# First eight cross projections in two rounded passes over split weights, and six attention biases added by VectorE

## The edit

The first eight cross projections (kinds k, q and v) are computed as the rounded source, unscaled, times weights that carry the scale and stand in two rounded parts: ScalarE writes scale x weight rounded (pair_hi), VectorE writes the rest (pair_lo), and TensorE makes one rounded pass over each, four matmuls to a chunk. Three pairs of buffers lie over the space of the later query halves. Three chunks are split at the end of the attention phase, five within the cross phase. The last four projections (kind x) stay as they were. From the seventh attention projection on, the one-hot matmul is left out; the bias rows are loaded to all partitions, and VectorE adds them while it takes the result out, in place of ScalarE's copy. Weight slots of the first eight cross chunks come free with the split and not with the projection. A few semaphores of GpSimd are merged, and the times of key units and of the source's rounding are moved.

```diff
+FIRST_ADDED, ADDED_RUN = 6, 3
...
+NSPLIT, NPAIR = 8, 3
...
-    wait(sp, k.projected, c - NW + 1)
+    if NA <= c - NW < NA + NSPLIT:
+        sp.wait_ge(k.w_lo_done, c - NW - NA + 1)
+    else:
+        wait(sp, k.projected, c - NW + 1)
     sp.dma_start(k.w[c % NW][:], k.d_w[c]).then_inc(k.w_loaded[c % NW], 16)
+
+
+class WeightSplits:
+
+
+    def __init__(self, k):
+        self.k = k
+
+    def split_hi(self, act, c):
+        k = self.k
+        slot, n = (NA + c) % NW, (NA + c) // NW + 1
+        act.wait_ge(k.w_loaded[slot], 16 * n)
+        if c == 0:
+            act.wait_ge(k.scales_done, 1)
+        if c >= NPAIR:
+            act.wait_ge(k.projected, NA + c - NPAIR + 1)
+        if c == NPAIR - 1:
+            act.wait_ge(k.values_made, NQUAD)
+        scale = k.in_scale[:, X_SOURCE[X_CHUNKS[c][0]], :]
+        for kc in range(KC):
+            ins = act.activation(k.pair_hi[c % NPAIR][:, kc, :], k.w[slot][:, kc, :], ACT.Copy, scale=scale[:, kc:kc + 1])
+        ins.then_inc(k.w_hi_done, 1)
+
+    def split_lo(self, dve, c):
+        k = self.k
+        slot = (NA + c) % NW
+        dve.wait_ge(k.w_hi_done, c + 1)
+        scale = k.in_scale[:, X_SOURCE[X_CHUNKS[c][0]], :]
+        for kc in range(KC):
+            ins = dve.scalar_tensor_tensor(k.pair_lo[c % NPAIR][:, kc, :], k.w[slot][:, kc, :], scale[:, kc:kc + 1],
+                                           k.pair_hi[c % NPAIR][:, kc, :].bitcast(F32), ALU.mult, ALU.subtract)
+        ins.then_inc(k.w_lo_done, 1)
 
 
...
-A_VALUES = 1.27
+A_VALUES, A_VALUES_ADDED = 1.27, 1.46
...
+A_BIAS_LOADS = (3.65, 6.5)
+A_WEIGHT_SPLITS = (13.4, 14.4, 15.4)
...
-    steps = [(-3, "turn_x", 0), (A_SCALES, "scales", 0)] + [(time, name, n) for name, times in A_CONTEXT.items() for n, time in enumerate(times)]
+    steps = [(at + lag, name, c) for c, at in enumerate(A_WEIGHT_SPLITS) for name, lag in (("w_hi", 0.0), ("w_lo", 0.1))]
...
-                    sp.wait_ge(b_zeroed, 1)
+                    sp.wait_ge(pool_made, B_ZEROED)
                     for row in (0, LO_ROW):
                         sp.dma_start(b_raw[row:row + NA, :], k.d_attn_b).then_inc(b_loaded, 16)
+                if step == "bias_rows":
+                    c = FIRST_ADDED + ADDED_RUN * n
+                    sp.dma_start(k.bias_rows[:, ADDED_RUN * n:ADDED_RUN * (n + 1), :].rearrange("p c n -> p (c n)"),
+                                 k.d_attn_b[c:c + ADDED_RUN, :].rearrange("(o c) n -> o (c n)", o=1).to_broadcast([T2, ADDED_RUN * CH])).then_inc(rows_loaded[n], 16)
...
+                if step == "w_hi":
+                    splits.split_hi(act, n)
...
-                if step == "copy":
+                if step == "copy" and n < FIRST_ADDED:
                     i = rope_n(n)
...
-                if step == "values":
+                if step == "values" and n < FIRST_ADDED:
                     act.wait_ge(k.projected, n + 1)
...
+                        if i == 3:
+                            ins.then_inc(k.scales_done, 1)
...
+                if step in ("copy", "values") and n >= FIRST_ADDED:
+                    dve.wait_ge(rows_loaded[(n - FIRST_ADDED) // ADDED_RUN], 16)
+                    dve.wait_ge(k.projected, n + 1)
+                    bias = k.bias_rows[:, n - FIRST_ADDED, :]
+                    if step == "copy":
+                        i = rope_n(n)
+                        wait(dve, tok_done, i - 1)
+                        dve.tensor_tensor(biased[i % 2], k.pj[n % 2], bias, ALU.add).then_inc(biased_done, 1)
+                    else:
+                        wait(dve, mixed, n // 3 - 1)
+                        dve.tensor_tensor(k.v[n // 3 % 2][:].rearrange("p h e -> p (h e)"), k.pj[n % 2], bias, ALU.add).then_inc(v_done, 1)
...
+                if step == "w_lo":
+                    splits.split_lo(dve, n)
...
                     for kc in range(KC):
-                        pe.matmul(k.pj[n % 2], xT[:, kc, :], k.w[n % NW][:, kc, :], start=kc == 0, stop=False)
+                        ins = pe.matmul(k.pj[n % 2], xT[:, kc, :], k.w[n % NW][:, kc, :], start=kc == 0, stop=n >= FIRST_ADDED and kc == KC - 1)
+                    if n >= FIRST_ADDED:
+                        ins.then_inc(k.projected, 1)
+                        continue
...
                     pe.matmul(k.pj[n % 2], k.hot[:, n:n + 1].to_broadcast([HOT, T2]), b_r, start=False, stop=True).then_inc(k.projected, 1)
...
-X_SOURCE_LAGS = {"source": -7.26, "source_q": -2.6, "source_s": -0.76}
+X_SOURCE_LAGS = {"source": -7.26, "source_q": -2.4, "source_s": -0.76}
...
+X_SPLIT_FIRST, X_WEIGHT_SPLITS = len(A_WEIGHT_SPLITS), {"w_hi": -1.6, "w_lo": -1.3}
 X_UNIT_LAGS = {"k_project": -0.07, "k_square": 0.81, "k_sums": 1.76}
-X_UNIT_PARTS = ((8, -11.79, -2.68), (16, -1.66, 10.53))
+X_UNIT_PARTS = ((8, -11.79, -2.68), (7, -1.66, 1.9), (9, 2.7, 10.53))
...
+    steps += [(c + lag, name, c) for c in range(X_SPLIT_FIRST, NSPLIT) for name, lag in X_WEIGHT_SPLITS.items()]
...
-        xq = sb("xq", [128, 4, KC, T2])
+        xq_r, xq = sb("xq_r", [128, 3, KC, T2], F32R), sb("xq", [128, KC, T2])
...
-                    act.wait_ge(xq_rounded, n + 1)
-                    for kc in range(KC):
-                        ins = act.mul(xq[:, i, kc, :], xq[:, i, kc, :], k.in_scale[:, i, kc:kc + 1])
-                    ins.then_inc(xq_done, 1)
+                    if sources[n] == "x":
+                        act.wait_ge(xq_rounded, n + 1)
+                        for kc in range(KC):
+                            ins = act.mul(xq[:, kc, :], xq[:, kc, :], k.in_scale[:, i, kc:kc + 1])
+                        ins.then_inc(xq_done, 1)
...
+                if step == "w_hi":
+                    splits.split_hi(act, n)
...
-                    quantise(dve, link, xq[:, X_SOURCE[sources[n]]], xy[:, n], xw[:], xm[:]).then_inc(xq_rounded, 1)
+                    quantise(dve, link, xq[:] if sources[n] == "x" else xq_r[:, n], xy[:, n], xw[:], xm[:]).then_inc(xq_rounded, 1)
...
+                if step == "w_lo":
+                    splits.split_lo(dve, n)
...
                 if step == "project":
                     kind, j = X_CHUNKS[n]
-                    pe.wait_ge(xq_done, sources.index(kind) + 1)
-                    weights_there(pe, k, NA + n)
+                    if kind == "x":
+                        pe.wait_ge(xq_done, 1)
+                        weights_there(pe, k, NA + n)
+                    else:
+                        pe.wait_ge(xq_rounded, sources.index(kind) + 1)
+                        pe.wait_ge(k.w_lo_done, n + 1)
                     if n >= 2:
 
                         old = n - 2
@@ -970,9 +1050,13 @@
                             pe.wait_ge(v_done, value_n[old] + 1)
                         else:
                             pe.wait_ge(tok_done, norm_n[old] + 1)
-                    for kc in range(KC):
-                        ins = pe.matmul(k.pj[n % 2], xq[:, X_SOURCE[kind], kc, :], k.w[(NA + n) % NW][:, kc, :],
-                                        start=kc == 0, stop=kc == KC - 1)
+                    if kind == "x":
+                        terms = [(xq[:, kc, :], k.w[(NA + n) % NW][:, kc, :]) for kc in range(KC)]
+                    else:
+                        source = xq_r[:, sources.index(kind)]
+                        terms = [(source[:, kc, :], w[n % NPAIR][:, kc, :]) for w in (k.pair_hi, k.pair_lo) for kc in range(KC)]
+                    for i, (x, w) in enumerate(terms):
+                        ins = pe.matmul(k.pj[n % 2], x, w, start=i == 0, stop=i == len(terms) - 1)
                     ins.then_inc(projected, 1)
                 if step == "turn":
...
+        k.bias_rows = over("bias_rows", "q_hi", [T2, NA - FIRST_ADDED, CH], 3 * KC * CH)
+        pair = 2 * KC * CH
+        k.pair_hi, k.pair_lo = ([nc.alloc_sbuf_tensor_at(f"pair_{name}{j}", [128, KC, CH], F32R, offset=start["q_hi"] + 4 * (pair * j + at))
+                                 for j in range(NPAIR)] for name, at in (("hi", 0), ("lo", KC * CH)))
```

More of the change, by code:

```diff
@@ L347, in attention_order @@
 def attention_order():
-    steps = [(-3, "turn_x", 0), (A_SCALES, "scales", 0)] + [(time, name, n) for name, times in A_CONTEXT.items() for n, time in enumerate(times)]
+    steps = [(at + lag, name, c) for c, at in enumerate(A_WEIGHT_SPLITS) for name, lag in (("w_hi", 0.0), ("w_lo", 0.1))]
+    steps += [(-3, "turn_x", 0), (A_SCALES, "scales", 0)] + [(time, name, n) for name, times in A_CONTEXT.items() for n, time in enumerate(times)]
     times = spread(*A_UNIT_PARTS)
@@ L357, in attention_order @@
         steps += [(c, "project", c)]
-        steps += [(c + A_VALUES, "values", c)] if kind == "v" else [(c + lag, name, c) for name, lag in A_CHUNK_LAGS.items()]
+        steps += [(c + (A_VALUES if c < FIRST_ADDED else A_VALUES_ADDED), "values", c)] if kind == "v" else [(c + lag, name, c) for name, lag in A_CHUNK_LAGS.items()]
         steps += [(c + lag, name, j) for name, lag in A_HEAD_LAGS.items()] if kind == "k" else []
@@ L367, in attention_loads @@
```

(30 more changed lines are left out.)

## The computation

```python
q = jnp.einsum('bpd,hde->bphe', resid_pre, W_Q) + b_Q      # k, v alike
...
def _div_clamp_fp8(x, scale):
    y = jnp.clip(x.astype(jnp.float32) / scale, -FP8_MAX, FP8_MAX)
    y = y.astype(jnp.bfloat16).astype(jnp.float32)
    return _fp8_roundtrip(y)

def _fp8_linear_pertensor(x, wq, w_scale, in_scale):
    xq = _div_clamp_fp8(x, in_scale)
    return jnp.einsum('bsi,oi->bso', xq * in_scale, wq) * w_scale
...
q = _fp8_linear_pertensor(ln_out, wq, wq_scale, q_in_scale).reshape(b, s, g, hpg, d)
q = _ln(q, qln_w, qln_b)
k = _fp8_linear_pertensor(ln_out, wk, wk_scale, k_in_scale).reshape(b, s, g, d)
k = _ln(k, kln_w, kln_b)
v = _fp8_linear_pertensor(ln_out, wv, wv_scale, v_in_scale).reshape(b, s, g, d)
core = _gqa(q, k, v).reshape(b, s, nh * d)
qx = _fp8_linear_pertensor(ln_out, wqx, wqx_scale, qx_in_scale).reshape(b, s, g, hpg, d)
qx = _ln(qx, qxln_w, qxln_b)
```

## The kernel as it stood

| | |
|---|---|
| measured, median of 3 | 378.69 us |
| profiled execution, its own time | 377.81 us |
| its span on the slowest core | 376.0 us (cores 375.1 to 376.0) |
| TensorE busy | 360.1 us (96%) |
| VectorE busy | 232.1 us (62%) |
| ScalarE busy | 204.2 us (54%) |
| GpSimd busy | 119.8 us (32%) |
| granted TensorE clock, all cores | 1.0 |
| chain that ended last | PE 81%, DVE 5%, ACT 4%, DMA 4%, POOL 3% |

### Profiler output for the unedited kernel

One profiled execution on the slowest core, in us unless ns is written; L12 is line 12 of the kernel. 1 busy time (PEld: TensorE's weight loads), 2 busy tenths in 40 slices (PEclk: granted clock), 3 DMA queues, 4 the chain that ended last, 5 costly groups with the idle time before them and its releaser, 6 DMA issues.

```text
span 376.0 us, 6015 instructions; the slowest of 8 cores (375.1 to 376.0 us)
## 1 busy us (share of the span) xinstructions
PE 360.1 (96%) x2098; PEld 299.2 (80%) x2098; DVE 232.1 (62%) x592; ACT 204.2 (54%) x416; POOL 119.8 (32%) x112
## 2 busy tenths in 40 slices
PE   6699999998999999989999999999999999999997
PEld 4256676886765677678879999997999999999995
DVE  2588847653594668784755455445542748688976
ACT  1356565642857766674867567447644685231110
POOL 2414747657355454684003012003030036300000
PEclk9999999999999999999999999999999999999999
DMA  6997351920664331026796524331627155999920
GB/s 185 269 251 215 80 173 28 269 66 0 127 167 127 113 112 56 1 84 134 157 230 160 135 83 123 83 83 35 164 61 239 29 168 151 239 312 330 331 75 13
DMA packets 21021, 53.18 MB, mean 141 GB/s; under 512 B 2816, under 2 KB 8064, under 8 KB 20864
## 3 DMA queue, kind: packets, MB, share of 16 engines
q1 hardware_dynamic: 20992, 52.80, 50.6%
HBM read 52.58 MB, written 0.21 MB: 140 GB/s over the span
## 4 chain that ended last, share of the span: by engine, by line
PE 81%; DVE 5%; ACT 4%; DMA 4%; POOL 3%; issue 1%; SPq 1%; ACTq 0%
PE banks L1460 16%; PE banks L215 14%; PE banks L1433 14%; PE banks L1707 8%; PE banks L1444 5%; PE banks L1716 4%; PE banks L974 4%; DMA spare<-ctx_wk_dram 4%; PE banks L630 3%; PE banks L665 2%; POOL krs L191 2%; PE banks L1471 1%; PE banks L1486 1%; PE banks L659 1%; PE banks L1487 1%
## 5 line engine op out<-in xcount | busy, mean ns | idle before, releaser
L1372 DVE TENSOR_TENSOR PT_lo<-banks,PT_hi 125x512 fp32r<-125x512 f32 x42 | 27.8, 685 | 36.9 <-ACT PT_hi L1276 36.8
L1460 PE MATMUL banks<-PT_hi,c_c_hi 125*128 125x256 f32 (+1 forms) x144 | 44.4, 308 | 0.2 <-issue 0.2
L1276 ACT ACTIVATE PT_hi<-banks 125x512 fp32r<-125x512 f32 x42 | 23.9, 595 | 37.3 <-PE banks L1444 37.3
L1460 PE MATMUL banks<-PT_lo,c_c_hi 125*128 125x256 f32 (+1 forms) x144 | 43.3, 301 | 0.0
L1460 PE MATMUL banks<-PT_hi,c_c_lo 125*128 125x256 f32 (+1 forms) x144 | 43.3, 300 | 0.0
L199 DVE TENSOR_REDUCE kss<-sq 125x4 f32<-125x512 f32 x48 | 32.3, 679 | 13.6 <-ACT sq L173 13.5
L1333 POOL TENSOR_TENSOR c_c_lo<-sq,c_c_hi 125x768 fp32r<-125x768 f32 x8 | 14.8, 1848 | 72.5 <-ACT c_c_hi L1309 72.5
L173 ACT ACTIVATE sq<-banks 125x512 f32<-125x512 f32 x48 | 28.7, 601 | 15.8 <-PE banks L215 15.7
L191 POOL TENSOR_TENSOR krs<-kss,mhalf 125x16 f32<-125x16 f32 x12 | 36.3, 3024 | 1.0
L1433 PE MATMUL banks<-cT_hi,q_hi 128*128 128x500 f32 x84 | 34.3, 408 | 0.0
L1433 PE MATMUL banks<-cT_hi,q_lo 128*128 128x500 f32 x84 | 32.8, 391 | 0.0
(11 more groups left out here) (278 smaller groups left out, 867.7 us busy)
## 6 DMA issues: line engine op xcount, KB each, us to landing
w<-w_dram SPq DMA_DIRECT2D x24, 512.0 KB, 6.2
stageT<-ctxT_dram SPq DMA_DIRECT2D x15, 250.0 KB, 5.9
w_in_q<-w_dram SPq DMA_DIRECT2D x7, 512.0 KB, 6.8
d_w<-w_dram SPq DMA_DIRECT2D x14, 256.0 KB, 13.8
d_w<-w_dram SPq DMA_DIRECT2D x6, 512.0 KB, 15.4
sq<-ctx_dram SPq DMA_DIRECT2D x8, 375.0 KB
stageT<-proj_w_dram SPq DMA_DIRECT2D x9, 256.0 KB, 4.1
spare<-attn_wo_dram SPq DMA_DIRECT2D x4, 512.0 KB, 6.9
```

Source lines behind the costliest of these rows:

```text
L1276: act.activation(k.PT_hi[0:TT_C, SLOT_OF[i], 4 * r:4 * r + 4, :], turned_at(i, r), ACT.Copy).then_inc(PT_hi_done, 1)
L1372: dve.tensor_tensor(k.PT_lo[0:TT_C, at[0], at[1], :], turned_at(i, r), k.PT_hi[0:TT_C, at[0], at[1], :].bitcast(F32), ALU.subtract).then_i ...
L1460: ins = pe.matmul(mixed_at(n, kc), c[:, j, kc * 128:(kc + 1) * 128], p[0:TT_C, slots(n), j, :], start=j == 0 and t == 0, stop=j == NT_C - ...
```

## Timing with the edit

Change in run time: +1.6%.

The changed kernel takes 385.29 us against 378.88 us before, a ratio of 1.0156 (95% interval 1.0135 to 1.0177). One execution, in which the granted clock of the cores of one die was about 0.86 to 0.93, took 410.56 us and is left out of the ratio; the four others took 384.15 to 385.35 us. The profiled execution took 385.23 us, with a span of 383.4 us on core 5, the slowest; the cores span 379.3 to 383.4 us, where before they lay between 375.1 and 376.0 us.

The account below looks back on a forecast made before the run. TensorE was taken to bound the kernel in the cross phase. From 378.7 us: minus 7.7 (6.3 projections, 1.4 biases), plus 2.5 waits, plus 0.3 bias additions, minus 0.5 source scaling, giving 373.3 us, range 371.0 to 376.3.

Parts of the forecast that it names:

- added waits: 2.5 us for TensorE waiting on late head statistics in the cross phase, plus 0.3 us for bias additions in the attention phase.
- the price of the passes: Cross projections: two rounded passes take 0.93 us instead of 1.72 us, saving 0.79 us for each of eight, 6.3 us.
- that of the biases: Attention phase: six bias matmuls of 0.23 us go, saving 1.4 us; their additions on VectorE are charged 0.3 us.
- that the saved work lies on the path because other TensorE work stands ready: TensorE's 7.7 us saving was taken as nearly all on the path, with key units ready behind each shortened piece.
- the 0.5 us for source scalings: Start of the cross phase: scaling of three sources leaves the path, perhaps 0.5 us gained.
- that the three splits ahead of the cross phase are free: Three of the eight weight splits lie ahead of the cross phase; the prediction charged nothing for them.
- the five splits inside the cross phase: They bring VectorE about 6.8 us within some 20 us already holding 11.3 us, so TensorE waits: 2.5 us charged.
- My strongest way to the other side: Five cross-phase splits queue ahead of head statistics and key sums, TensorE waits over 8 us: about 380 us; slower 0.06.
- the moved key units: Key units moved in the cross phase: the prediction's sum has no term for the move.
- the granted clock is full there, so I keep it: Two stretches of the cross phase: TensorE's granted clock was taken to stay full, with no time charged.

## Review

### Why the prediction was wrong

I forecast 373.3 us (371.0 to 376.3) from TensorE's work: 7.7 us less of it, nearly all on the path, with 2.8 us for added waits and 0.5 us gained by three source scalings that leave the path. The kernel took 385.29 us.

**The main cause.** Two things were put into in-order queues ahead of work that TensorE waits for, and they add up. The weight splits, on ScalarE and VectorE: with seven of the eight left out the kernel takes 379.5 us in place of 385.3, 5.8 us less. And a power step on GpSimd, over the sums of a group of keys: with two of them put back where they stood before the change it takes 382.4 us, 2.9 us less. With both, 376.7 us, 8.6 us less. A third cause, the other moved steps (the rounding of the sources, and the key units, which are matmuls over the context's keys that fill TensorE between the chunks), shows only on cores at full clock. The table gives the time of the kernel, and the mean span of those cores whose granted TensorE clock, averaged over the span, was 0.999 or more; in brackets how many such spans there are.

| kernel | time, us | span at full clock, us |
|---|---|---|
| before | 378.9 | 375.1 (32) |
| changed | 385.3 | 379.6 (6) |
| changed, five splits of the cross phase left out | 382.2 | 377.4 (9) |
| changed, seven splits left out | 379.5 | 374.5 (14) |
| changed, two powers back | 382.4 | 378.4 (21) |
| changed, seven splits left out, two powers back | 376.7 | 373.3 (21) |
| changed, seven splits left out, all moved steps back | 376.3 | 371.3 (15) |
| before, with only the moved steps | 383.4 | 378.4 (6) |

At full clock seven splits cost 5.1 us, the two powers 1.2 us, the other moved steps 2.0 us. The rest of what the slowest core lost is clock.

**Right: the price of the passes. Near: that of the biases.** I took 0.93 us for a projection in two rounded passes, and the chain has 0.94 for 1.72 before. The Trainium skill says, in "FP8 and Floating Point Precision", section "TensorE Precision Notes", that true FP32 goes through the array in four passes. The trace is near that: one such matmul takes 0.86 us in the chain, 3.7 times the 0.235 us of a rounded one. For the six biases I took 1.4 us gained on TensorE and 0.3 us lost to VectorE, 1.1 us in all; with the matmuls put back the kernel takes 1.6 us more.

**Wrong: that the saved work lies on the path because other TensorE work stands ready.** This is the step on which the size of the gain rested. With one split left and all moved steps back, the gain is 2.0 us by the slowest core and 3.8 us at full clock, of 7.7. A part of the loss can be placed. At the start of the cross phase a chain of rounding, statistics, power and scaling on the other engines ends with the first turn of heads on TensorE. It is 18.3 us long before the change (95.9 to 114.2 us) and 18.3 us in that run (95.0 to 113.3 us). TensorE makes two projections meanwhile, and then waits for the scaled heads (tok). The first and last piece on TensorE and the wait, before (core 7) and in that run (core 2); the wait is the same on all eight cores of each:

```profile
95.89 4.29 PE banks L215 x18
...
114.16 0.60 PE banks L984 x4
PE banks L984 <- ACT tok L839: 0.8, 1, 0.8
...
95.02 4.30 PE banks L218 x18
...
113.30 0.60 PE banks L1070 x4
PE banks L1070 <- ACT tok L912: 2.4, 1, 2.4
```

The wait grew by 1.6 us, just what two projections save. Key units are a fixed amount of other work; when a chunk's matmuls shrink, the chain beside them does not. Later in the cross phase the step held: TensorE is busy there for 29.63 of 30 us between 120 and 150 us, and for 30.00 before. The same chain shows that the 0.5 us for source scalings was no gain: it holds none of them before, and without them it is as long. In the changed kernel itself, where the splits make TensorE wait, one full-precision pass a chunk in place of the two rounded ones makes 6.3 us more work and takes 388.3 us, 3.0 us longer.

**Wrong: that the three splits ahead of the cross phase are free.** I charged nothing for them, as VectorE and ScalarE looked half idle there. The chain of the changed kernel at the attention's end says otherwise:

```profile
67.95 1.33 ACT pair_hi L296 x2
...
69.98 0.74 DVE pair_lo L305
70.73 0.55 DVE sc L650
...
74.17 1.23 ACT pair_hi L296 x2
...
76.09 0.75 DVE pair_lo L305
76.84 1.78 DVE kss L201 x3
78.62 0.34 DVE x L666
```

Each split holds the queue for about 1.4 us, first ScalarE's and then VectorE's, and behind it stand the masked scores (sc), the sums of key units (kss) and the sum into x that frees a bank for TensorE. TensorE is busy for 25.50 us between 66 and 96 us, before for 28.76, and for 27.70 with one split left. Two of the three, left out on top of the other five, give 2.7 us. The Trainium skill has the rule in "PSUM — Partial Sum Buffer", section "Engine vs sequencer instructions": the queues of ScalarE, VectorE and GpSimd are strict FIFO. The trace agrees: in these rows the scores start at 70.73 us and the sums at 76.84 us, just as the split ahead of them ends.

**Near: the five splits inside the cross phase.** I charged 2.5 us, from 6.8 us of VectorE work in 20 us that held 11.3; leaving them out gives 3.1 us, and the trace has VectorE busy for 18.2 of 20 us from 120 to 140 us. ScalarE, at 17.4 of 20, was as full, which I did not count. My strongest way to the other side had this mechanism, at about 380 us, but I gave a slower kernel a chance of only 0.06.

**Missed: the moved key units.** I put them at nothing. The amount of work is the same, but not the order. The power of a key group moves with its units, and its time in the list slipped from 10.31 to 9.34, ahead of the last weighing at 9.44. So 3.0 us of GpSimd work went ahead of a 0.9 us step that TensorE had to have, at a place with no other work left. The chain of the changed kernel:

```profile
150.57 1.02 POOL b_hrs L962
...
151.66 0.20 POOL b_hsh L964
...
152.24 3.01 POOL krs L193
155.25 0.91 POOL sc L967
...
156.20 0.86 PE banks L1111 x4
157.06 2.58 PE banks L217 x6
```

In the kernel before, the moved steps alone, without any split, make 378.8 us into 383.4 us. The other part, 2.0 us at full clock, goes with key units that now run ahead of the later chunks and are missing beside them: with seven splits left out and the powers back, TensorE is busy for 26.21 of 30 us from 120 to 150 us (first row, core 0), and with all moved steps back for 29.63 (second row, core 2). The move bought something too: the wait for the scaled heads at the start of the cross phase is 0.9 us in the first of these kernels and 2.4 in the second.

```profile
120.00:150.00 30.00, 26.21 (x144) 19.73 (x143) 20.18 (x85) 21.18 (x67) 14.91 (x19) 1.00 0.26 84
...
120.00:150.00 30.00, 29.63 (x163) 22.40 (x162) 22.60 (x88) 22.35 (x71) 16.39 (x19) 1.00 0.26 87
```

**Wrong: "the granted clock is full there, so I keep it".** The last line of that chain is a key unit at 2.58 us in place of 1.41. The windows of this core:

```profile
150.00:156.00 6.00, 3.58 (x14) 1.95 (x13) 5.58 (x26) 3.89 (x14) 5.26 (x5) 1.00 0.00 1
156.00:160.00 4.00, 3.80 (x14) 3.21 (x15) 0.00 (x0) 0.00 (x0) 1.32 (x3) 0.57 0.00 0
```

TensorE worked for 3.58 of 6 us, and the clock was then granted at 0.57 on average, that is mostly the lower level of 1.2 GHz in place of 2.4. Not every core falls: core 0 is as busy from 150 to 160 us, 7.39 us against 7.38, at a clock of 1.00. In the profile of the changed kernel three of eight cores fall there (0.83, 0.83, 0.88). With the two powers put back TensorE is busy for 8.7 of these 10 us, and no core falls; before it is 9.9, and none falls; with the moved steps alone in the kernel before it is 7.4, and six of eight fall, to 0.83. These are one profiled execution each. They show that the wait made by the power step brings such falls about, on some cores and not on others; what decides which is not shown.

This is not the only fall. On core 5 the clock is also at 0.61 and 0.54 from 16 to 20 us, after TensorE was busy for 0.08 of 2 us, and at 0.68 from 172 to 176 us, each worth about as much as the one at 156 us. In four runs of the changed kernel, cores with a mean clock of 0.999 or more span 378.4 to 380.3 us, and those at 0.987 span 382.4 to 383.6 us. So of the 7.4 us by which the slowest core's span grew in the profile, about 4 us are waits that every core has, and some 3.5 us a lower clock, about a third of it after the power's wait. The Trainium skill says in "TensorE: Matmul & The Clock Gate", section "What's actually happening", that the array's clock is set by how busy it has been and is halved when it was idle; the falls at 16 and 156 us, each after idle time, agree.

What stays open is a part of the gain that did not come. Of the 3.9 us missing at full clock with one split left and all moved steps back, 1.6 us is the wait at the start of the cross phase. Another 1.1 us lies between 66 and 96 us, where the one split stands and TensorE is busy for 27.70 us in place of 28.76; no run leaves out that split too. The remaining 1.2 us is not placed.

### What to carry to other kernels

Where an engine is busy for 30 of 30 us, look at what it covers before its work is made cheaper: 7.7 us less work gave some 2 us at best here, and 3.8 us on cores that kept their clock; at the start of the cross phase the saving of two projections, 1.6 us, became a wait of 1.6 us, since the chain beside them kept its length. Price added work by what stands behind it in its queue, not by the idle share of its engine; two splits on half-idle engines cost 2.7 us. And when filler is moved, compare the order on every engine that its followers use: one 3.0 us power stood ahead of a 0.9 us step, and putting it and one more power back gave 2.9 us.

### What the hardware showed that I had not expected

**VectorE and GpSimd hold each other up.** This holds for some pairs of instructions. Rows of the timeline of the changed kernel, core 5 (start and length in us, engine, line, operation):

```profile
122.08 1.01 POOL L962 TENSOR_TENSOR b_hrs<-b_hve,mhalf 112x4 f32<-112x4 f32 x1 [1.00 <-DVE b_hve L998]
122.51 1.41 DVE L305 SCALAR_TENSOR_TENSOR pair_lo<-w,in_scale,pair_hi 128x512 fp32r<-128x512 f32 x2
123.17 0.80 POOL L964 TENSOR_TENSOR b_hsh<-b_hnm,b_hrs 112x4 f32<-112x4 f32 x1
...
130.59 2.47 DVE L305 SCALAR_TENSOR_TENSOR pair_lo<-w,in_scale,pair_hi 128x512 fp32r<-128x512 f32 x2
130.83 0.56 POOL L964 TENSOR_TENSOR b_hsh<-b_hnm,b_hrs 112x4 f32<-112x4 f32 x1
131.35 1.16 POOL L182 TENSOR_TENSOR PT_lo<-stageT,PT_hi 128x500 fp32r<-128x500 f32 x1
```

The tiny GpSimd step b_hsh, 0.20 us in the chain at 151.66 us, takes 0.80 us when it meets a split, and ends 0.05 us after it; it stands in a chunk's chain. The other way round, the split that meets GpSimd's work of 1.16 us takes 2.47 us instead of 1.41. It is not every pair: a sum of key units (kss, L201) that met the same GpSimd work at 119.94 us took its usual 0.68 us, and a split at 125.15 us took 1.41 us while a power ran. So the splits also cost time on an engine that does none of their work. What the two share is not shown by these rows, and no run separates this share from the 5.8 us.

**A small gap can reach the time twice.** On the slowest core 2.4 us of idle time within 6 us were followed by 4 us at a clock of 0.57. Other cores had the gap and kept a clock of 1.00; with eight cores, one that falls can set the time. With one split left and all moved steps back, the full-clock cores gained 3.8 us over before and the kernel 2.0 us.
